# An expert layer with routed tokens: each expert's weights loaded as two 512 KB transfers, each with a semaphore of its own

### Which function is being tuned?

```python
B, T, D, F, E, C = 4, 512, 256, 512, 16, 128          # N = B*T = 2048 tokens
xprev = concat([shift_state[:, None, :], x[:, :-1]], axis=1)
xk = x + (xprev - x) * time_maa_k
xr = x + (xprev - x) * time_maa_r
e_idx = token_ids.reshape(N) * 5099 % E
pos = rank of the token among those of its expert      # tokens past C slots are dropped
slot = where(pos < C, e_idx * C + pos, E * C)
expert_in = xk rows put in their slots                 # (E, C, D)
h = square(relu(einsum('ecd,edf->ecf', expert_in, w_key)))
expert_out = einsum('ecf,efd->ecd', h, w_value)
y = expert_out rows taken back to their tokens
out = x + sigmoid(xr @ w_recept.T) * y
```

### Which lines change?

The transfer of an expert becomes two, one for each matrix, with two sets of eight semaphores in place of one. The first product waits for the first half alone and the rounding of the second weights for the second half alone. In the loop over experts the first half is issued after the first product of the expert eight earlier, the second half after the rest of that expert's second weights.

```diff
-        w_in = [sem(f"w_in{s}") for s in range(WS)]
+        w1_in, w2_in = ([sem(f"{w}_in{s}") for s in range(WS)] for w in ("w1", "w2"))
...
                 if e >= WS:
                     sp.wait_ge(h_done, e - WS + 1)
+                sp.dma_start(wt[e % WS][:, 0:W2], weights[e][:, 0:W2]).then_inc(w1_in[e % WS], 16)
+                if e >= WS:
                     sp.wait_ge(w2_lo_done, e - WS + 1)
-                sp.dma_start(wt[e % WS][:, :], weights[e]).then_inc(w_in[e % WS], 16)
+                sp.dma_start(wt[e % WS][:, W2:2 * W2], weights[e][:, W2:2 * W2]).then_inc(w2_in[e % WS], 16)
                 if e == 4:
                     fill(sp, range(1, B))
...
             def round_w2(e):
-                act.wait_ge(w_in[e % WS], 16 * (e // WS + 1))
+                act.wait_ge(w2_in[e % WS], 16 * (e // WS + 1))
...
             def first_product(e):
                 w1 = wt[e % WS][:, 0:W2].rearrange("p (k f) -> p k f", k=DK)
-                pe.wait_ge(w_in[e % WS], 16 * (e // WS + 1))
+                pe.wait_ge(w1_in[e % WS], 16 * (e // WS + 1))
```

### Where does the old version spend its time?

How to read it: one execution, slowest core, us unless ns; L and a number is a source line. 1 busy time by engine, 2 the same in 40 slices (tenths; PEclk the granted TensorE clock), 3 DMA queues, 4 the chain that set the end, 5 groups by cost and what they waited for, 6 DMA issues and landing times.

```text
span 93.8 us, 1877 instructions
## 1 busy us (share of the span) xinstructions
PE 78.3 (83%) x654; PEld 73.7 (79%) x654; DVE 74.8 (80%) x169; ACT 61.7 (66%) x121; POOL 57.4 (61%) x64
## 2 busy tenths in 40 slices
PE   0025998799999999999999999999999999999000
PEld 0024425799999999999999999999999999998000
DVE  2699812986999999999999999999999999974300
ACT  2609601388797877969697979797887979694000
POOL 6309677781000488888797978888888707165500
PEclk9999999999999999999999999999999999999965
DMA  1999947799998999999999999995311110101110
GB/s 28 389 398 426 419 133 196 218 405 417 482 416 358 386 426 414 421 414 423 412 419 419 419 410 409 418 416 217 114 59 50 56 50 7 51 12 38 56 56 0
DMA packets 4777, 25.46 MB, mean 271 GB/s; under 512 B 1012, under 2 KB 1014, under 8 KB 2656
## 3 DMA queue, kind: packets, MB, share of 16 engines
q1 hardware_dynamic: 2544, 18.36, 47.5%
q0 software_dynamic: 2048, 6.20, 18.6%
q10 hardware_dynamic: 176, 0.79, 2.3%
HBM read 23.34 MB, written 4.19 MB: 293 GB/s over the span
## 4 chain that ended last, share of the span: by engine, by line
PE 77%; DVE 8%; DMA 7%; issue 1%; POOL 1%; ACT 0%; DVEq 0%
PE ps_h L482 31%; PE ps_y L506 25%; PE ps_r L493 13%; PE ps_tr L471 7%; DMA pair<-pairs,gather_idx 4%; DMA tok<-ids 2%; DVE k_val L357 1%; PE ps_r L458 1%; POOL out L220 1%; DVE base_val L344 1%; DVE running L338 1%; DVE xkT L380 1%; DVE rank L353 1%; PE ps_r L460 0%; DVE ps_tr L374 0%
## 5 line engine op out<-in xcount | busy, mean ns | idle before, releaser
L482 PE MATMUL ps_h<-xkT,wt 128*128 128x128 f32 x256 | 31.3, 275 | 0.5 <-DVE xkT L380 0.5
L482 PEld LDWEIGHTS ps_h<-xkT,wt 128*128 128x128 f32 x256 | 30.0, 192 | 0.7 <-issue 0.7
L212 POOL TENSOR_TENSOR orow<-pair,gated 128x256 f32<-128x256 f32 x15 | 19.1, 1276 | 16.6 <-DMA out<-x 10.0
L398 DVE TENSOR_TENSOR w_lo<-wt,w_hi 128x1024 fp32r<-128x1024 f32 x16 | 20.0, 1251 | 2.0
L204 POOL DMA_INDIRECT pair<-pairs,gather_idx x16 | 17.1, 1067 | 5.5 <-issue 4.6
L220 POOL DMA_INDIRECT out<-orow,scatter_idx x16 | 16.2, 1010 | 5.1 <-POOL orow L212 4.2
L255 ACT ACTIVATE w_hi<-wt 128x1024 fp32r<-128x1024 f32 x16 | 16.8, 1049 | 0.3 <-DMA wt<-weights 0.3
L275 ACT ACTIVATE xrT_hi<-ps_tr 128x256 fp32r<-128x256 f32 x16 | 6.1, 384 | 10.0 <-DVE ps_tr L380 10.0
L506 PE MATMUL ps_y<-w_hi,hT_hi 128*128 128x256 f32 x64 | 11.5, 303 | 0.0
L259 ACT ACTIVATE relu<-ps_h 128x512 f32<-128x512 f32 x16 | 9.6, 598 | 3.0 <-PE ps_h L482 1.5
L393 DVE TENSOR_TENSOR hT_lo<-ps_h,hT_hi 128x512 fp32r<-128x512 f32 x16 | 11.0, 685 | 0.4 <-ACT hT_hi L269 0.4
(11 more groups left out here) (55 smaller groups left out, 103.0 us busy)
## 6 DMA issues: line engine op xcount, KB each, us to landing
wt<-weights SPq DMA_DIRECT2D x16, 1024.0 KB, 17.3
out<-x SPq DMA_DIRECT2D x3, 512.0 KB, 11.8
out<-x ACTq DMA_DIRECT2D x1, 512.0 KB, 6.7
cst<-consts ACTq DMA_DIRECT2D x1, 258.0 KB, 2.8
pair<-pairs,gather_idx POOLq DMA_INDIRECT x16, 7.3
out<-orow,scatter_idx POOLq DMA_INDIRECT x16, 3.1
tok<-ids SPq DMA_DIRECT2D x1, 8.0 KB, 2.3
```

Of the source, the lines that this page charges most:

```text
L212: pool.tensor_tensor(orow[e % OS][:, :], pair[e % PS][:, D:2 * D], gated[e % OS][:, :], ALU.add).then_inc(added, 1)
L398: nc.vector.tensor_tensor(w2_lo[e % 2][:, :], wt[e % WS][:, W2:2 * W2], w2_hi[e % 2][:, :].bitcast(F32), ALU.subtract).then_inc(w2_lo_done, 1)
L482: ins = nc.tensor.matmul(ps_h[e % 2][:, f * C:(f + 1) * C], w1[:, k, f * P:(f + 1) * P], xkT[e % 2][:, k * C:(k + 1) * C], start=(k == 0), ...
```

### How fast was the old version?

| | |
|---|---|
| time, median of 3 runs | 95.95 us (95.59 to 95.98) |
| the profiled execution's own time | 95.92 us |
| its span | 93.8 us, granted TensorE clock 0.98 |
| PE busy | 78.3 us (83%) |
| DVE busy | 74.8 us (80%) |
| ACT busy | 61.7 us (66%) |
| POOL busy | 57.4 us (61%) |
| DMA queue of SyncE (q1) | 2544 packets, 18.36 MB, 47.5% of 16 engines |
| weights, issue to landing | 16 transfers of 1024 KB, median 17.3 us |
| PE's idle time put to a DMA | 0.3 us, once, for the gathered rows |

### Faster or slower?

Change in run time: +0.68%.

The changed kernel takes 96.25 us (median of 11 runs, 95.69 to 96.84) against 95.69 us for the kernel before in the same comparison (11 runs, 95.25 to 96.03): ratio 1.0068, 95% interval 1.0044 to 1.0093. It is slower, by about 0.65 us.

A forecast was written before the change was run, and what follows sets the result against it. The prediction took TensorE, busy without a gap from 17 to 86.8 us, as the bound; 0 removed and 0 added on the path, give or take a tenth or two, gave 95.95 us, range 95.4 to 96.6 us.

The forecast's parts named there:

- TensorE is busy without a gap from 17 us: TensorE from 17 to 86.8 us: busy throughout at full granted clock, 4.38 us an expert, no matmul added or taken away.
- The weights are off the path that sets the end: Weight arrivals: not on the path; the tightest, expert 5's, lands at 34.3 us, used at 37.53, slack 3.2 us.
- the change moves only their transfers, worth 0: Weight transfers: same bytes, twice the transfers, half the row length; earlier first halves and refills gain 0.
- Two more issues cost about 1 us ahead of expert 5's weights: Queue ahead of expert 5's weights: 0.58 us per issue, but the queue is full and preceding bytes set the landing.
- A tenth or two in how the first gather shares the engines: First gather beside expert 2's weights on the DMA engines: the sum's uncertainty, a tenth or two of a us either way.
- The strongest way to a slower end: Up to expert 5's landing: 4 KB rows a fifth below 401 GB/s, stalls about 1 us, 96.9 us; over 0.5% slower: 0.17.

### Why was the prediction wrong?

The forecast was no change, 95.95 us. The kernel became 0.68% slower (0.44 to 0.93%).

**Main cause.** TensorE waits for no weights in either kernel. But halving the transfers of experts 0 to 4 makes two other transfers late, which share the DMA engines or the queue with them: the first gather of token rows, and the copy of x into the output. With the transfers of experts 0 to 4 put back whole, and the other 22 halves, their semaphores and their separate refills kept, the ratio to the kernel before is 0.9988 (0.9971 to 1.0005). With only experts 0 to 2 halved, which are beside the gather, it is 1.0061 (1.0035 to 1.0088); with only experts 3 and 4 halved, which are ahead of the copy, it is 1.0046 (1.0021 to 1.0070). Beside the gather the row length is enough: with rows of 4 KB at 16 transfers of 1 MB the ratio is 1.0081 (1.0047 to 1.0114). For the copy it is the two more transfers issued ahead of it: its last part went out at 20.1 us in place of 18.6, and at 18.7 us with rows of 4 KB at 16 transfers.

**Point by point.**

- *TensorE is busy without a gap from 17 us, and the change adds no work to it.* Right of the kernel before and of the work: an expert still costs 4.38 us, except at experts 13 and 14, where TensorE has to wait.
- *The weights are off the path that sets the end.* Right of the weights: the tightest arrival, that of expert 5, moved from 34.3 to 36.1 us, and nobody waits for it. It is the step from there to "the change moves only their transfers, worth 0" that failed. The same queue and the same 16 engines carry two transfers that are on the path or close to it, and the prediction costed the change only by the weights' own arrival.
- *Two more issues cost about 1 us ahead of expert 5's weights, but their landing is set by the bytes before it.* Wrong: with the same bytes ahead, the second half of these weights was issued at 21.4 us in place of 19.3 and landed at 36.1 us in place of 34.3. And the price was put on the weights alone, though the copy of x stands in the queue between experts 4 and 5, behind the same two issues: its last part went out at 20.1 us in place of 18.6.
- *A tenth or two in how the first gather shares the engines.* The right place, too small a term. The first gather took 4.02 to 4.09 us in the four traces with 8 KB rows in the first three experts and 4.16 to 4.64 us in the five with 4 KB rows, 0.1 to 0.6 us more. With only those three experts halved the loss was 0.61%, some 0.6 us.
- *The strongest way to a slower end: rows of 4 KB move a fifth more slowly, and expert 5's weights come late.* The first half happened in part: up to 10.4 us the rate was 318 to 335 GB/s in the five traces with 4 KB rows in the first three experts and 364 to 373 GB/s in the other four, 8 to 15% less. From 17 to 40 us it was 365 GB/s with all transfers halved and 391 with rows of 4 KB at 16 transfers, in place of 401. The second half did not happen. The price stood at the wrong consumer.

**The step that was missing altogether.** The copy of x lies behind experts 3 and 4 in SyncE's queue. With these two halved its last part was issued at 20.1 to 20.4 us (three traces), against 18.3 to 18.7 us in the six others, among them that with rows of 4 KB at 16 transfers; from issue to landing it took 12.8 to 14.0 us against 12.7 to 13.6. GpSimd may begin its residual adds only when the copy has landed, in the changed kernel at 33.05 us in place of 31.43 us. From 69 us on the adds then run when two of VectorE's rests begin (a rest is the second weights less their rounded part, an operand of the second product), and these take 1.67 and 1.76 us in place of 1.23 us. The lerps behind them, which make the operand of the next first product, are late, and TensorE needs 67.32 us in place of 66.82 us from expert 1's first product to the end. When GpSimd alone was made to wait, with no transfer changed, the same two rests took 1.68 and 1.75 us, TensorE needed 67.30 us, and the ratio was 1.0028 (1.0006 to 1.0050).

GpSimd, once late, stays late: in each period of 4.38 us a rest holds up an add (1.70 to 1.74 us in place of 0.74, before), a gather (2.00 us in place of 1.01, after) or a scatter (up to 2.02 us, with only experts 3 and 4 halved). Which one it is goes by how long after the start of expert 1's first product the first add begins. Each row is one profiled execution, named by what was changed:

| kernel | first add behind that start, us | rests over 1.5 us | TensorE from there to its last product, us |
|---|---|---|---|
| changed, experts 3 and 4 whole | 11.00 | 0 | 66.82 |
| experts 0 to 2 halved | 11.16 | 0 | 66.83 |
| before | 11.41 | 0 | 66.82 |
| rows of 4 KB, 16 transfers | 12.06 | 0 | 66.82 |
| changed, experts 0 to 4 whole | 12.37 | 2 | 67.33 |
| changed | 13.14 | 2 | 67.32 |
| GpSimd alone delayed | 13.37 | 2 | 67.30 |
| experts 3 and 4 halved | 14.41 | 3 | 67.36 |

(With 3 and 4 halved the third long rest is an early one, 1.62 us at 34.45 us.) All eight traces fall to one side or the other of a step between 12.06 and 12.37 us. (The ninth, in which two adds were made to wait, is left out.) With the transfers of experts 0 to 4 whole the step was passed too, in an execution of 95.96 us, so the collision is not tied to halves; how often each kernel meets it is not known. The two costs work against each other here: where the first gather is late, TensorE starts later, and GpSimd is less late against it. That is a reason, argued from this table and not tested by itself, why 0.61% and 0.46% add up to no more than 0.68%.

**The pages.** For the adds and rests the trace shows that the one that starts second is held: an add begun at 65.38 us, 0.09 us into a rest, took 1.74 us, and a rest begun at 69.57 us, 0.16 us into an add, took 1.67 us. The Trainium skill's page "SBUF — State Buffer", section "Who interferes with whom", says this: a VectorE instruction with two inputs in SBUF contends with a GpSimd instruction that reads SBUF, and the order of issue decides who blocks; the trace agrees. The same section infers that such an instruction does not stall GpSimd's making of DMA descriptors; here a gather's whole instruction begun 0.11 us into a rest took 2.00 us and not 1.01, so the measurement decides. The gather also reads its list of rows from SBUF, and which part of it was held is not shown.

For the rows, 8 KB against 4 KB at the same 16 transfers made a ratio of 1.0081. The Trainium skill's page "DMA: Bandwidth & Descriptors", section "Specifications", gives 512 bytes as the least transfer for full rate, by which both lengths would be alike; the runs here differ from that.

**What stays open.** Why 4 KB rows are slower is not shown: for SyncE's queue the page of the profile gives 47.5% of 16 engines over a span of 93.8 us before and 50.3% over 94.0 us after, which is 44 us more of one engine's time for 2304 more packets, 19 ns each; that is 6%, less than the fall of the rate up to 10.4 us. Nor do the profiles show the longer executions: the kernels with 4 KB rows in the first three experts had a longest run of 96.7 to 96.9 us among those that the ratios compare, the others none over 96.6 us, and the profiled ones were shorter than that (95.75 to 96.07 us). In the traces TensorE's first product began at 16.90 to 17.29 us with these rows and at 16.77 to 17.00 us without, so the way from a late gather to the whole loss of 0.6 to 0.8% is argued from the gathers' lengths and not seen in a profile. A first gather later still than 4.64 us would fit, and was not seen. Another way is open: in three of the runs of 96.68 to 96.84 us the mean granted clock was 0.96, against 0.97 to 0.99 in all others on record; none of the three was profiled, so whether the clock fell while TensorE still worked is not known.

### What carries over to other kernels?

When a transfer is off the path, ask what else stands behind it in its queue and beside it in the engines before its change is priced at zero; here a copy and a gather of rows paid for weights that TensorE did not wait for. Each transfer more in a queue is also paid by what stands behind it. Split a transfer along the dimension that keeps its rows long (not tried here), or split only those that lie behind everything urgent: with the transfers ahead of the copy whole the split cost nothing, and it gained nothing either, since TensorE had not waited for the weights. An engine with time to spare that shares something with a nearly full one should be looked at by the place of its instructions in the period, not by its busy share.

### What did the runs show of the hardware that was not expected?

- Rows of 4 KB against 8 KB in the first transfers: 318 to 335 GB/s in place of 364 to 373 GB/s up to 10.4 us, with a busy share of the DMA engines that fell less (0.86 to 0.92 against 0.92 to 0.93). Rows of 4 KB at an unchanged number of transfers are among the former.
- Two more transfers ahead of the copy of x, with the same bytes, moved the issue of its last part from 18.6 to 20.1 us, and from there it took as long to land as before (12.8 against 12.7 us).
- A rest on VectorE lengthens a gather's or scatter's instruction on GpSimd that begins inside it: from 1.01 to 2.00 us, and from 1.00 to 1.70 us. A scatter that begins 0.21 us ahead of a rest (69.46 against 69.67 us, before) leaves both as they are, 1.00 and 1.23 us.
- Without changing a transfer, a delay of GpSimd of some 2 us cost TensorE 0.5 us some 36 us later.
